# Three stages of an attention layer in one stream, bfloat16 stacks, one bank for the woven jobs

## The diff under test

The three blocks become one, `layers_block`. The program is written out for all 16 batches with no loop on registers. The first batch is projected alone; the second is projected while the first unit's maxima and attention run. Then, in each pass over the 4 units of a batch, the projection two batches ahead and the finish one batch behind are laid between the steps of attention. The last batch is finished alone.

- PSUM: three single banks for scores (were two double ones), one for values, three for maxima, shift and output transposes, one (`X_BANK`) for all woven projection and finish jobs. One exp now covers one head: 3072 activations for 1536.
- A woven job is a small matmul group (256 columns) into the one bank, emptied by ScalarE or VectorE; there are 28 for the projection of a batch and 22 for its finish. They go in only at gaps, two in each attention step.
- The projection's three parts are made in pieces of 256 columns; v is copied by ScalarE; both copies of the transposed x are made by ScalarE. The first norm is applied by ScalarE. Clip, mask and magic are in halves of 512 columns. Outside attention, most tiles have one buffer instead of two.

```diff
-STEP_OVERHEAD = 128
-RING = 3
+S_BANKS = 3
+BANKS = 4
+X_BANK = (0,)
+M_BANK = (1, 2, 3)
+ALL_BANKS = (0, 1, 2, 3)
+COLS = 256
+BETWEEN = 0.95
...
     for s in range(NS):
...
+        for h in range(HG):
+            out.append(Event("scores", u, s, h, cols / 2400 + 0.05))
+            lay_jobs()
+            if h == 1:
+                out.append(Event("gap", u, 0))
+                if s >= LAG or not first:
...
+                    out.append(Event("values", u + du, behind, 0, cost))
...
+        out.append(Event("gap", u, 1))
...
+def project_items(ahead, h, fills):
+    slots = []
+    for c in range(KC):
+        pe = Event("p_xt", ahead, c, h, 0.55, fills)
+        slots.append([pe, Event("p_xt_copy", ahead, c, h, needs=pe)])
...
+    for i in range(NG * 2):
+        pe = Event("p_qk", ahead, i, h, 0.95, fills, needs=xt_last)
+        slots.append([pe, Event("p_hi", ahead, i, h, needs=pe), Event("p_left", ahead, i, h, needs=pe),
+                      Event("p_mid", ahead, i, h, needs=pe), Event("p_lo", ahead, i, h)])
...
+    for t in range(HT):
+        pe = Event("p_v", ahead, t, h, 0.95, fills)
+        slots.append([pe, Event("p_v_copy", ahead, t, h, needs=pe)])
...
+def weave(base, slots):
...
+        room, point = 1, e.kind == "gap"
+        while items and items[0][0] <= spent:
+            due, item = items[0]
+            if item.fills:
+                if not point or (e.x == 0 and due + 0.6 * slot_cost > spent):
+                    break
+                point = False
...
+            out.append(item)
+            items.pop(0)
...
+    segments = [(0, weave([], project_script(0, ALL_BANKS)))]
+    segments.append((0, weave(first_maxima() + group_events(0, first=True), project_script(1, X_BANK))))
+    for it in range(loops):
+        base = [e for u in range(1, NG + 1) for e in group_events(u)]
...
+            slots = full_script(2, -1, X_BANK)
...
+        segments.append((it, weave(base, slots)))
...
-        s_ps = [m.ps(f"a_s{i}", [P, 2, HALF]) for i in range(2)]
+        s_ps = [m.ps(f"a_s{i}", [P, HALF]) for i in range(S_BANKS)]
         pv_ps = m.ps("a_pv", [P, HALF])
-        ring = [m.ps(f"a_ring{i}", [P, HALF]) for i in range(RING)]
+        bank = [m.ps(f"a_bank{i}", [P, HALF]) for i in range(BANKS)]
...
+                            pe.wait_ge(exp_done, EXPS * group + HG * s + h + 1 - S_BANKS)
+                        nc.tensor.matmul(s_ps[(HG * s + h) % S_BANKS][:, 0:cols],
...
-                        nc.scalar.activation(probs[s % PROBS][:, 2 * pair:2 * pair + 2, 0:cols],
-                                             s_ps[pair][:, :, 0:cols], ACT.Exp, scale=SCALE).then_inc(exp_done, 1)
+                        nc.scalar.activation(probs[s % PROBS][:, h, 0:cols], s_ps[(HG * s + h) % S_BANKS][:, 0:cols],
+                                             ACT.Exp, scale=SCALE).then_inc(exp_done, 1)
...
+                    if e.kind == "f_x1":
...
+                        nc.scalar.activation(x1[h][:, x, :], y1[:, x, :], ACT.Identity, scale=rstd[0][:, x:x + 1],
+                                             bias=offset[0][:, x:x + 1]).then_inc(x1_ready, 1)
...
-            project_block(nc, W, A, S, T, nb)
-            attend_block(nc, W, S, T, nb)
-        finish_block(nc, W, A, S, nb)
+        layers_block(nc, W, A, S, T, nb)
```

More of the change, by code:

```diff
@@ L16 @@
 from contextlib import ExitStack
+from dataclasses import dataclass
 FP32 = mybir.dt.float32
@@ L502, in group_events, with after @@
-def group_events(u, first=False, last=False):
-    cost = {"max": lambda i: MAXIMA[i][2] * MAXIMA[i][4] + 64, "out": lambda c: 700, "shift": lambda c: 350}
-    todo = job_list()
-    jobs_cost = sum(cost[kind](x) for kind, _, x in todo)
-    steps_cost = sum(3 * (step_columns(s)[1] + STEP_OVERHEAD) for s in range(NS))
-    jobs_spent = steps_spent = 0
-    out = [("begin", u, 0)]
+@dataclass(frozen=True)
+class Job:
+    number: int
+    bank: int
+    before: int
+    @property
+    def after(self):
+        return self.before + 1
@@ new lines, with attention_jobs @@
+@dataclass
+class Event:
+    kind: str
+    u: int
+    x: int = 0
+    h: int = 0
+    cost: float = 0.0
+    fills: tuple = ()
+    job: object = None
+    needs: object = None
+    first: bool = False
+    bank: int = 0
+    turn: int = 0
+    place: int = 0
+def attention_jobs():
+    out = [Event("max", 1, i, 0, MAXIMA[i][2] * (MAXIMA[i][4] + 100) / 960, M_BANK) for i in range(len(MAXIMA))]
+    out[0].first = True
+    out.insert(22, Event("out", 0, 0, 0, 0.9, M_BANK))
+    out.insert(MAXIMA_HALF + 9, Event("shift", 1, 0, 0, 0.3, M_BANK))
+    out.insert(10, Event("out", -1, 1, 0, 0.9, M_BANK))
+    out.insert(7, Event("shift", 0, 1, 0, 0.3, M_BANK))
+    return out
@@ new lines, in group_events @@
+def group_events(u, first=False, last=False):
+    todo = attention_jobs()
+    for e in todo:
+        e.u += u
+    jobs_cost = sum(e.cost for e in todo)
+    todo = [e for e in todo if not (e.u < u and first) and not (e.u > u and last)]
+    steps_cost = sum(8 * step_columns(s)[1] / 2400 + 0.4 + BETWEEN for s in range(NS))
+    jobs_spent = steps_spent = 0.0
+    halves = [sum(e.kind == "max" and MAXIMA[e.x][0] < HT for e in todo),
+              sum(e.kind == "max" and MAXIMA[e.x][0] >= HT for e in todo)]
+    out = [Event("begin", u)]
+    evacuated_at = {}
@@ L528, in group_events @@
+            out.append(e)
+            if e.kind == "max":
+                half = int(MAXIMA[e.x][0] >= HT)
+                halves[half] -= 1
+                if halves[half] == 0:
+                    out.append(Event("maxima_done", e.u, half, needs=e))
+                    out.append(Event("split", e.u, half, needs=e))
     for s in range(NS):
         if s == SPREAD_AT:
-            out.append(("spread", u, 0))
-        for pair in range(2):
-            out.append(("scores", u, s, pair))
-            steps_spent += step_columns(s)[1] + STEP_OVERHEAD
-            lay_jobs()
@@ L543, in group_events, with first_maxima @@
     return out
+def first_maxima():
+    out = [Event("begin", -1), Event("spread", -1)]
+    left = {0: MAXIMA_HALF, 1: len(MAXIMA) - MAXIMA_HALF}
+    for i, (qt, _, heads, _, n) in enumerate(MAXIMA):
+        e = Event("max", 0, i, 0, heads * (n + 100) / 960, M_BANK, first=i == 0)
+        out += [e, Event("gap", 0, 1, cost=e.cost)]
+        half = int(qt >= HT)
+        left[half] -= 1
+        if left[half] == 0:
+            out += [Event("maxima_done", 0, half, needs=e), Event("split", 0, half, needs=e)]
+        if i == MAXIMA_HALF + 4:
+            out.append(Event("shift", 0, 0, 0, 0.3, M_BANK))
+    return out
@@ new lines, in finish_items, with ev @@
+def finish_items(ahead, h, fills):
+    def ev(kind, x=0, needs=None):
+        return Event(kind, ahead, x, h, needs=needs)
+    front, back = [], []
+    for c in range(KC):
+        pe = Event("f_ot", ahead, c, h, 0.55, fills)
+        front.append([pe, ev("f_ot_copy", c, pe)])
+    ot_last = pe
+    front[-1].append(ev("f_load_o", 0, pe))
+    adds = []
+    for t in range(HT):
+        pe = Event("f_pj", ahead, t, h, 0.95, fills, needs=ot_last)
+        front.append([pe, ev("f_add1", t, pe)])
+        adds.append(pe)
+        if t:
+            front[-1].append(ev("f_stats1", t - 1, adds[t - 1]))
+    front[-1].append(ev("f_load_x", 0, pe))
+    middle = [
+        [ev("f_stats1", HT - 1, adds[-1])],
+        [ev("f_aggr1"), ev("f_norm1")],
+        [],
+        [ev("f_x1", 0), ev("f_x1", 1)],
+        [ev("f_x1", 2), ev("f_x1", 3)],
+        [ev("f_scale", 0), ev("f_scale", 1)],
+        [ev("f_clip", 0), ev("f_clip", 1)],
+        [ev("f_and", 0), ev("f_and", 1)],
+        [ev("f_magic", 0), ev("f_push", 0), ev("f_magic", 1)],
+        [ev("f_pull", 0), ev("f_push", 1), ev("f_pull", 1)],
+        [],
+    ]
+    pe = Event("f_qt", ahead, 0, h, 0.75, fills)
+    back.append([pe, ev("f_qt_copy", 0, pe), ev("f_qt_copy", 1, pe)])
+    qt_last = pe
+    adds = []
+    for t in range(HT):
+        pe = Event("f_ff", ahead, t, h, 0.85, fills, needs=qt_last)
+        back.append([pe, ev("f_add2", t, pe)])
+        adds.append(pe)
+        if t:
+            back[-1].append(ev("f_stats2", t - 1, adds[t - 1]))
+    after = [
+        [ev("f_stats2", HT - 1, adds[-1])],
+        [ev("f_aggr2"), ev("f_norm2")],
+        [],
+        [ev("f_result", 0), ev("f_result", 1)],
+        [ev("f_result", 2), ev("f_result", 3), ev("f_store")],
+    ]
+    return front, middle, back, after
@@ new lines, in weave @@
+def weave(base, slots):
+    base_cost = sum(e.cost for e in base if e.kind != "max")
+    items = []
+    for k, slot in enumerate(slots):
+        for r, e in enumerate(slot):
+            items.append(((k + r / len(slot)) / len(slots) * base_cost, e))
+    slot_cost = base_cost / max(1, len(slots))
+    out, spent = [], 0.0
+    for e in base:
+        if e.kind != "gap":
+            out.append(e)
+        spent += 0 if e.kind == "max" else e.cost
+        room, point = 1, e.kind == "gap"
```

(149 more changed lines are left out.)

887 lines of the change are left out of this document (365 added, 522 removed).

## What the kernel has to compute

```python
# batch x: (16, 1024, 256) float32, 16 heads of 16
qkv = x @ (sigma_qkv[0] / sigma * W_qkv)          # sigma from one power step
att = einsum('bhqd,bhkd->bhqk', q, k) * 16 ** -0.5
att = where(causal == 0, big_neg, att)
att = softmax(att, axis=-1)
a = einsum('bhqk,bhkd->bhqd', att, v) -> (b, n, d)
a = a @ (sigma_proj[0] / sigma * W_proj)
x1 = layernorm(x + a)
x_q = clip(x1 / input_scale, -448, 448).astype(float8_e4m3fn)
out = layernorm(x1 + x_q * input_scale @ (weight_fp8 * weight_scale).T + bias)
```

## Where the time went without the edit

| | |
|---|---|
| time, median of 3 | 2725.13 us (2725.0 to 2726.59) |
| the profiled execution's own time, and its span | 2727.59 us, 2725.9 us |
| busy TensorE, VectorE, ScalarE, GpSimd | 2523.0, 2152.7, 1605.7, 884.0 us |
| exp of the scores on ScalarE (L761) | 1536 activations, 1215.1 us |
| remainder of q and k on VectorE (L398) | 128 of 512 columns, 88.5 us |
| first norm applied on VectorE (L1083) | 128 of 256 columns, 106.6 us |
| DMA, mean | 101 GB/s |

### Profiler output for the unedited kernel

One profiled execution on the slowest core, in us unless ns is written; L12 is line 12 of the kernel. 1 busy time (PEld: TensorE's weight loads), 2 busy tenths in 40 slices (PEclk: granted clock), 3 DMA queues, 4 the chain that ended last, 5 costly groups with the idle time before them and its releaser, 6 DMA issues. The chain is left out here.

```text
span 2725.9 us, 48550 instructions
## 1 busy us (share of the span) xinstructions
PE 2523.0 (93%) x16532; PEld 1133.3 (42%) x16532; DVE 2152.7 (79%) x6635; ACT 1605.7 (59%) x2213; POOL 884.0 (32%) x1491
## 2 busy tenths in 40 slices
PE   6999987999999999999999999999999999677765
PEld 3555552333333333333333333333333333565554
DVE  3444436888888888888888888888888885699997
ACT  2444434666666666666666666666666667244443
POOL 2444431222222222222222222222222222477775
PEclk8999996999999999999999999999999999899998
DMA  3666685545545545545545645544645640334442
GB/s 126 231 230 231 232 197 111 79 66 77 80 66 76 80 66 75 81 66 75 81 66 75 82 66 74 82 66 74 82 66 73 81 68 11 117 132 134 138 139 85
DMA packets 266262, 275.03 MB, mean 101 GB/s; under 512 B 87329, under 2 KB 204194, under 8 KB 266018
## 3 DMA queue, kind: packets, MB, share of 16 engines
q1 hardware_dynamic: 249122, 255.15, 49.0%
q10 hardware_dynamic: 16896, 16.78, 1.7%
HBM read 169.61 MB, written 100.66 MB: 99 GB/s over the span
## 5 line engine op out<-in xcount | busy, mean ns | idle before, releaser
L761 ACT ACTIVATE a_probs<-a_s 128x1024 f32<-128x1024 f32 (+3 forms) x1536 | 1215.1, 812 | 612.4 <-PE a_s L691 597.6
L796 DVE CUSTOM_DVE_ANT_0 a_masked<-a_ring,w_causal 128x128 f32<-128x128 f32 (+3 forms) x2048 | 882.4, 481 | 98.2 <-PE a_ring L726 74.5
L726 PE MATMUL a_ring<-a_k,a_q 96*128 96x512 bf16 (+3 forms) x3072 | 796.0, 331 | 39.4 <-PEq L279 23.6
L691 PE MATMUL a_s<-a_q,a_k 99*128 99x512 bf16 (+3 forms) x3072 | 760.1, 329 | 1.3 <-ACT a_probs L761 1.0
L855 POOL TENSOR_SCALAR_AFFINE_SELECT a_probs<-a_probs 128x512 f32<-128x512 f32 x512 | 325.4, 636 | 1312.3 <-ACT a_probs L761 1312.3
L801 DVE TENSOR_REDUCE a_row_part<-a_ring 128x1 f32<-128x512 f32 x1024 | 656.4, 681 | 90.9 <-PE a_ring L726 90.6
L711 PE MATMUL a_pv<-a_probs,a_v 128*32 128x512 f32 (+3 forms) x6144 | 655.0, 498 | 0.4 <-POOL a_probs L855 0.2
L691 PEld LDWEIGHTS a_s<-a_q,a_k 99*128 99x128 bf16 x3072 | 234.9, 98 | 570.9 <-ACT a_probs L761 326.0
L726 PEld LDWEIGHTS a_ring<-a_k,a_q 96*128 96x128 bf16 x3072 | 270.7, 97 | 395.3 <-DVE a_row_part L801 148.1
L336 PE MATMUL p_qkp<-p_xt,w_qk 128*128 128x512 f32 x512 | 233.5, 606 | 0.9 <-DVE p_xt L391 0.9
L398 DVE TENSOR_TENSOR p_left<-p_qkp,p_parts 128x512 f32<-128x512 f32 x128 | 88.5, 691 | 172.1 <-ACT p_parts L381 172.1
(11 more groups left out here) (102 smaller groups left out, 1919.0 us busy)
## 6 DMA issues: line engine op xcount, KB each, us to landing
scratch_qk<-p_parts SPq DMA_DIRECT2D x96, 512.0 KB, 3.8
a_k<-scratch_qk SPq DMA_DIRECT2D x384, 128.0 KB, 6.1
a_q<-scratch_qk SPq DMA_DIRECT2D x384, 128.0 KB, 6.6
p_x<-L_attn_batch SPq DMA_DIRECT2D x32, 512.0 KB, 5.7
scratch_v<-p_v SPq DMA_DIRECT2D x32, 512.0 KB, 5.4
a_vin<-scratch_v SPq DMA_DIRECT2D x64, 256.0 KB, 9.4
scratch_out<-a_out_n SPq DMA_DIRECT2D x128, 128.0 KB, 2.3
f_x<-L_attn_batch SPq DMA_DIRECT2D x32, 512.0 KB, 4.1
```

What stands on the lines that cost most here:

```text
L691: last = nc.tensor.matmul(s_ps[pair][:, i, 0:cols], k_stack[buf][0:STACK, h, kt * P:(kt + 1) * P], q_stack[buf][0:STACK, h, first:first + ...
L726: last = nc.tensor.matmul(bank[:, h * n:(h + 1) * n], q_stack[buf][0:ROWS, h0 + h, qt * P:(qt + 1) * P], k_stack[buf][0:ROWS, h0 + h, k0:k ...
L761: nc.scalar.activation(probs[s % PROBS][:, 2 * pair:2 * pair + 2, 0:cols], s_ps[pair][:, :, 0:cols], ACT.Exp, scale=SCALE).then_inc(exp_do ...
L796: last = nc.vector.tensor_tensor_reduce(out=masked[e[3] % RING][:, h * n:(h + 1) * n], in0=bank[:, h * n:(h + 1) * n], in1=W["causal"][:, ...
```

## Forecast, written ahead of the run

TensorE was taken as the bound: weights, ends, attention and woven matmuls sum to about 2560 us unfilled, 2410 with every gap filled. With a third to a half filled it predicted 2510 us, 8 times in 10 between 2430 and 2660.

## Timing with the edit

Slower: a run takes 6.4% more time than it did.

The kernel after takes 2898.55 us (2898.19 to 2909.32), the one before 2725.65 us beside it: a ratio of 1.0644, 95% interval 1.0619 to 1.0668. It is 6.4% slower. The forecast was 2510 us, with 2430 to 2660 around it.

What follows compares the result with a forecast made beforehand.

Steps and rivals of the forecast that it cites:

- the sum: Whole kernel: stage, weight and end times added to about 2560 us with no gap filled, about 2410 with every gap filled.
- About 2560 us if no gap is filled: Whole kernel: 40 weights, 24 first projection, 30 first maxima, 1835 attention, 593 woven matmuls, 40 last finish.
- A pass: One batch's attention with woven jobs: about 151 us, from 114.7 attention and 39.5 jobs, some 3 us filled.
- the filling I had expected: Attention's TensorE gaps, 150 us over the stage: a third to a half would be filled by woven jobs.
- The ends: Kernel start and finish: 24 us first projection alone, 30 us first maxima, 40 us last finish alone.
- the weights: Term of the sum for the weights: 40 us.
- The exp becomes twice as many, 284 us: ScalarE's exp in attention: each split pair costs 185 ns more, 1536 times, 284 us, with ScalarE still under TensorE.
- The gaps: TensorE in attention: a 2.88 us step holds 2.66 us of work, leaving 8 to 9%, 150 us over the stage.
- The way named for the other side: One bank for 800 woven jobs: 0.5 us stall each adds 400 us, about 2800 us; slower overall had chance 0.15.
- No engine became the limit: ScalarE at 2000 us and VectorE at 1960 us in all both stay under TensorE, at 80% of the span.

## Afterwards

### Why the prediction was wrong

**The main cause of the slowdown was not in the sum at all.** The prediction weighed engines and banks; it did not follow SyncE, whose queue had become one for all three stages, and its sum of engine times put waits for transfers at nothing. That is the step that failed first. Once a batch, the stores of the last woven pieces stood ahead of the next unit's stack loads in program order. They held 1.5 MB of loads back by some 15 us, to just before the moment when the row-maximum shifts had to land (small transfers into the q stack, without which the scores of the next unit cannot start). The shift was ready at 1208.9 us, was issued at 1212.1, and the score that needed it started at 1223.7; TensorE had waited 9.75 us. With nothing changed but the order on SyncE, loads ahead of those stores, the kernel took 2723.95 us in place of 2898.55: 174.6 us, as much as the kernel had lost against the one before. The period of a batch fell from 168.5 to 157.0 us. With the order left as it was and the bytes taken out of those loads it took 2794.65 us, so some 104 us were bytes in the way in the DMA engines; the other 71 us went only when the order changed too.

**Part of the price of the hole is the clock.** TensorE had been idle since 1213.9 us; its granted clock was 0.96 at 1216 to 1218 us and 0.50, its lower level of 1.2 GHz, from 1218 on. It stayed at 0.50 for another 4.3 us after TensorE was back at 1223.7, and was 0.99 from 1228 to 1233. At the lower level the matmul behind a score of 512 columns started 0.41 us after it, where 0.22 us is usual at full clock. Half speed for 4.3 us is an estimated 2.2 us, and with the wait, 9.8 us a pass against 0.7 with the loads first, this makes up the 11.5 us by which the period fell. With the loads first the clock is 1.00 over a stretch of 1256 us. The Trainium skill says in "TensorE: Matmul & The Clock Gate", in its Part 1 on the clock gate, that "the default state is throttled, and activity releases the throttle"; the windows around the hole agree, at 1.00 before it, 0.50 from 1218 to 1228 us and 0.99 after.

**"About 2560 us if no gap is filled" was the step that failed next.** Even without the hole the kernel took 2724 us. The 210 us over the forecast are in two terms:

- A pass. The forecast had about 151 us for it (39.5 for the woven jobs, 114.7 for attention, some 3 us filled); with the loads first it took 157.0. Attention's own period had been read 2.3 us too low: 117.0 us is what four units took in the kernel before. And the new order of attention costs more by itself: without any woven job a pass took 122.1 us. The jobs then added 34.9 us, 4.6 less than TensorE had been busy with them in their own stages, which is about the filling I had expected. What was gained by filling was lost by the order that makes room for it. That the filling came out near the forecast is in part luck: in attention alone TensorE waited 3.3 us a batch for the shift transfers, which the old order did not, and with the jobs in place 0.7 us, so the jobs filled a gap that the forecast did not know. Still in attention alone, putting the values back at the end of a step made the 122.1 us 125.9, and a fourth score bank left it at 122.0; neither removed that wait, and why the shift comes later in the new order was not found. Six us over 13 passes are 78 us.
- The ends. The forecast had 24 us for projecting the first batch alone, 30 for the first maxima and 40 for the last finish. They took 69, 54 and 55: 84 us more. One batch alone has nothing beside it to fill its waits: TensorE was busy 29 us of the 69, at a granted clock of 0.70, and in the 54 us it stood 22.0 us for the first stacks and 14.6 us for the second batch's x. Outside the 13 full passes the kernel with the loads first took 2722 - 13 x 157.0 = 681 us, where the forecast had 547. Of these 134 us the ends are 84; the weights took 29 us and not 40; and the rest, some 60 us, lies in the batches that do not have all three stages beside each other. Loading the second batch's x ahead of the first stacks took 11 us off this.

Together, against the kernel before: there, projection and finish had stages of 385 and 395 us, 48.8 us a batch, which shrank to 34.9. That is 13.9 us gained a batch and 5.1 lost, 141 us over 16; the ends took all of it back, and so the kernel with the loads first is level with the one before: beside 16 periods of 157.0 us it has 210 us, the one before 73 beside 16 of 165.8.

**"The exp becomes twice as many, 284 us."** The reason was right, that ScalarE has room, and the size was wrong. Split in two in the kernel before, with all else kept, the exps were busy for 1300.7 us and not 1215.1, so 86 us more, and the time did not move (2725.9 us). The durations themselves add up as forecast (3072 of 497 ns against 1536 of 812 ns, 280 us more); what the sum missed is that back-to-back exps overlap. In the kernel after the exps were busy for 1407.5 us, 192 more than before; that fewer of them follow each other directly there is likely, but not shown.

**The gaps were read a little too large.** A step of 2.88 us with 2.66 us of work leaves 7.6%, 140 us over the stage, and not "8 to 9%, 150 us". This moves the forecast by a few us only.

**The way named for the other side** was the one bank that all woven jobs share, with 0.5 us of stall for each. The direction came out on that side, the reason did not: with two banks for the woven jobs, and so only two for the maxima, the kernel was slower, 2779.7 against 2723.95 us. With one bank, TensorE's weight loads for the woven jobs waited 2.3, 2.0 and 0.9 us over four passes for the VectorE and ScalarE steps that empty it, about 1.3 us a pass where 0.5 us a job would be 25. The price of a second bank that is not taken from the maxima stays untested.

**What was right.** No engine became the limit: after, VectorE was busy 2067 us and ScalarE 1897, within 110 us of the 1960 and 2000 forecast.

### What to carry to other kernels

When stages are merged into one stream, write down the order of the queue that issues transfers as carefully as that of the engines: a store that waits for the end of one stage must not stand ahead of the loads of the next, and a small transfer that others wait for must not be issued behind megabytes. Before summing what overlap saves, price the two ends, where one batch runs alone, and measure how long the host stage takes in the new order without its guests; here these took about 140 and 82 us of a gain of 222.

### What the runs showed of the hardware that was not expected

- A hole of 9.75 us on TensorE cost more than its length: the granted clock fell to 0.50 in it and stayed there for another 4.3 us of work.
- Four shift transfers, issued over 2.8 us, let the next score start 11.6 us after the first issue, behind 1.5 MB of stack loads and 1.25 MB of others. With the loads cut to 8 columns, and as many transfers, the wait fell from 9.8 us to 3.1 us a pass. The Trainium skill says in "DMA: Bandwidth & Descriptors", where it treats queues, rings and completion order, that each DMA engine takes descriptors in the order of its ring; this agrees with both numbers, though no run here looks at a single ring.
- An exp split into two back-to-back ones added only 56 ns of busy time each (85.6 us over 1536), where the durations of separate ones had suggested 185: they overlap.
